# Attention inside tokens: wide products between small ones, and three mask steps on one engine

**Profiler page.** One profiled execution on the slowest core, in us unless ns is written; L12 is line 12 of the kernel. 1 busy time (PEld: TensorE's weight loads), 2 busy tenths in 40 slices (PEclk: granted clock), 3 DMA queues, 4 the chain that ended last, 5 costly groups with the idle time before them and its releaser, 6 DMA issues. The chain is left out here.

```text
span 2518.4 us, 39116 instructions
## 1 busy us (share of the span) xinstructions
PE 2372.2 (94%) x13576; PEld 2005.8 (80%) x13576; DVE 1446.6 (57%) x2894; ACT 1093.9 (43%) x2565; POOL 878.6 (35%) x894
## 2 busy tenths in 40 slices
PE   7999999999999999979999999799899979999977
PEld 5888888888888888758888888588678967888855
DVE  5666666666666666666666666532444255666644
ACT  4444444444444444455544444300134226566531
POOL 6333333333333323225343342222323025455432
PEclk9999999999999999989999999899896579999978
DMA  4111111100111110021111110110150020100011
GB/s 135 41 41 40 40 40 40 34 21 30 40 40 40 40 40 9 9 77 59 43 50 42 42 33 1 59 53 23 34 151 1 1 65 14 29 17 14 1 27 37
DMA packets 83903, 97.42 MB, mean 39 GB/s; under 512 B 9056, under 2 KB 60384, under 8 KB 83808
## 3 DMA queue, kind: packets, MB, share of 16 engines
q1 hardware_dynamic: 83808, 96.15, 12.8%
HBM read 89.84 MB, written 6.29 MB: 38 GB/s over the span
## 5 line engine op out<-in xcount | busy, mean ns | idle before, releaser
L107 PE MATMUL quad<-self_w_lo,self_hT_hi 128*128 128x512 f32 (+1 forms) x1024 | 353.4, 345 | 0.0
L109 PE MATMUL quad<-self_w_hi,self_hT_hi 128*128 128x512 f32 (+1 forms) x1024 | 346.4, 338 | 0.0
L108 PE MATMUL quad<-self_w_hi,self_hT_lo 128*128 128x512 f32 (+1 forms) x1024 | 345.9, 338 | 0.0
L392 POOL TENSOR_TENSOR self_ms<-self_ss,self_epsilon 128x4 f32<-128x4 f32 x128 | 69.0, 539 | 546.5 <-DVE self_ss L465 542.3
L108 PEld LDWEIGHTS quad<-self_w_hi,self_hT_lo 128*128 128x128 f32 x1024 | 195.1, 191 | 24.1
L107 PEld LDWEIGHTS quad<-self_w_lo,self_hT_hi 128*128 128x128 f32 x1024 | 195.0, 190 | 23.8
L109 PEld LDWEIGHTS quad<-self_w_hi,self_hT_hi 128*128 128x128 f32 x1024 | 194.9, 190 | 21.6
L543 ACT ACTIVATE self_sq<-self_tok 128x512 f32<-128x512 f32 x128 | 80.8, 631 | 292.1 <-DVE self_tok L458 292.1
L554 ACT ACTIVATE self_probs<-quad,self_nmax 128x256 f32<-128x256 f32 x256 | 121.6, 475 | 187.8 <-DVE self_nmax L474 187.8
L1522 POOL TENSOR_SCALAR latent_probs<-latent_probs,latent_rsum 128x320 f32<-128x320 f32 x128 | 137.6, 1087 | 171.7 <-DVE latent_rsum L1580 171.7
L604 PE MATMUL quad<-self_kT,self_qT 128*128 128x256 f32 x512 | 150.4, 381 | 3.6 <-ACT self_probs L554 2.8
(11 more groups left out here) (333 smaller groups left out, 6522.1 us busy)
## 6 DMA issues: line engine op xcount, KB each, us to landing
self_raw<-in_L_attn_Wq_dram SPq DMA_DIRECT2D x16, 512.0 KB, 3.8
self_raw<-in_L_attn_Wk_dram SPq DMA_DIRECT2D x16, 512.0 KB, 4.9
self_raw<-in_L_attn_Wv_dram SPq DMA_DIRECT2D x16, 512.0 KB, 5.8
self_raw_o<-in_L_attn_Wo_dram SPq DMA_DIRECT2D x16, 512.0 KB, 6.5
context_raw_q<-in_L_xattn_q_dram SPq DMA_DIRECT2D x8, 1024.0 KB, 5.5
context_raw_o<-in_L_xattn_o_dram SPq DMA_DIRECT2D x8, 1024.0 KB, 5.3
experts_raw<-in_L_experts_dram SPq DMA_DIRECT2D x8, 1024.0 KB, 5.3
latent_raw<-in_L_xattn_q_dram SPq DMA_DIRECT2D x4, 768.0 KB, 5.0
```

The costliest lines, as they stand in the source:

```text
L107: pe.matmul(out, a_hi, b_lo, start=start, stop=False)
L108: pe.matmul(out, a_lo, b_hi, start=False, stop=False)
L109: return pe.matmul(out, a_hi, b_hi, start=False, stop=stop)
```

**Old kernel.**

| | us |
|---|---|
| median of 3 runs (2512.19 to 2515.69) | 2515.59 |
| the profiled execution | 2520.16 |
| its span in the profile | 2518.4 |
| TensorE busy in the span | 2372.2 |
| stretch from the first scores step to the last weighing | 1884.7 to 2011.4 |
| granted TensorE clock, 1884.70 to 1917.63 | 0.76 |
| granted TensorE clock, 1917.63 to 2011.40 | 0.50 |

**Computes.**

```python
def _L1_attn_ref(hidden_states, wq, bq, wk, bk, wv, bv, wl, bl):
    B, S, E = hidden_states.shape
    H, D = (32, 16)
    q = (hidden_states @ wq.T + bq).reshape(B, S, H, D)
    k = (hidden_states @ wk.T + bk).reshape(B, S, H, D)
    v = (hidden_states @ wv.T + bv).reshape(B, S, H, D)
    scores = jnp.einsum('bshd,bstd->bsht', q, k) / np.sqrt(D)
    probs = jax.nn.softmax(scores, axis=-1)
    return jnp.einsum('bsht,bstd->bshd', probs, v).reshape(B, S, E)
```

**Change tried.** Between the small products, at every fourth of the 16 positions, TensorE now issues one 128 x 128 by 512 product on the weights that lie in the SBUF anyway; its result goes to a PSUM bank that is free or is overwritten, and nobody reads it. In a scores step these are 4, in a weighing step (two halves of the sequence) 8. The masked queries of blocks 0, 1 and 2 are made by GpSimd alone, all four batches; ScalarE makes its two batches from block 3 on. The two waits for the values move from ahead of scores 2 to the start of weigh 0.

```diff
+    SHARED = 3
+    WIDE_EVERY = 4
...
                     for b in range(B):
-                        if b not in ON_ACT:
+                        if m < SHARED or b not in ON_ACT:
                             out, source, own_rows = masked(m, b)
                             ins = pool.tensor_scalar(out, source, own_rows, None, ALU.mult)
...
                 def mask_queries(m):
-                    if m == 0:
-                        act.wait_ge(spread_loaded[0], 16 * B * QC * KC)
-                    if m >= RING:
-                        act.wait_ge(score_ready, m - 1)
+                    act.wait_ge(score_ready, m - 1)
...
-                    if m + RING < BLOCKS:
+                    if SHARED <= m + RING < BLOCKS:
                         mask_queries(m + RING)
...
-                mask_queries(0)
-                mask_queries(1)
...
-                    pe.wait_ge(queries_act, m + 1)
+                    if m >= SHARED:
+                        pe.wait_ge(queries_act, m - SHARED + 1)
                     pe.wait_ge(queries_pool, m + 1)
                     if m >= RING:
                         pe.wait_ge(shifted_ready, m - 1)
                     for i in range(BLOCK):
+                        if i % WIDE_EVERY == 0:
+                            wide_product(core.proj[0] if m > RING else core.outp[0])
...
+                def wide_product(out):
+                    pe.matmul(out[:, :], w.hi[:, 0, 0:P], w.hi[:, 0, :], start=True, stop=True)
...
                 def weigh(m):
+                    if m == 0:
+                        pe.wait_ge(proj_free, use_of(3, 0, 0) + RING)
+                        pe.wait_ge(v_moved, KC * HALVES)
                     pe.wait_ge(probsT_ready, m + 1)
...
                         for i in range(BLOCK):
+                            if i % WIDE_EVERY == 0:
+                                wide_product(core.proj[0])
...
-                pe.wait_ge(proj_free, use_of(3, 0, 0) + RING)
-                pe.wait_ge(v_moved, KC * HALVES)
                 for m in range(BLOCKS):
                     if m + RING < BLOCKS:
                         scores(m + RING)
```

**After the run.** New time over old: 1.0198, so slower.

The changed kernel takes 2564.97 us (median of 4 runs, 2559.78 to 2569.17) against 2515.64 us of the kernel before in the same session: 49 us more, a ratio of 1.0198 with a 95% interval of 1.0177 to 1.0219, so the kernel is slower, clear of the noise. The profiled execution has a span of 2562.9 us, 44.5 us more than the execution profiled before, whose 2520.16 us lay above the median there; TensorE is busy for 47.5 us more.

What follows compares the result with a forecast made beforehand. TensorE was taken as the bound at clock 0.50. A held clock gives 24 us, earlier third scores some 5, value moves 3 less four wide products in each of two scores steps: about 31 us, so 2484 us, range 2472 to 2520.

Steps and rivals of the forecast that it cites:

- That TensorE sets the pace in these steps, at half clock: Five scores and eight weighing steps, 1917.63 to 2011.40: TensorE busy for all 93.77 us at granted clock 0.50.
- That the clock would hold at 1.00: Same scores and weighing steps: wide products keep the clock at 1.00, about 70 us in place of 93.77.
- this other way out: Scores and weighing steps: wide products do not suffice, clock stays at 0.50, about 2543 us; slower given 0.31.
- What a wide product costs: Wide products in scores and weighing: about 0.23 us each at clock 1.00, 0.4 us at 0.50, as in the projections.
- its rival: Scores and weighing at clock 0.50: wide products add about 34 us, less some 6 us, about 2543 us; slower 0.31.
- What a held clock would have given: Scores steps about 4.7 us, weighing steps about 5.8 us at clock 1.00: 24 us less over five and eight steps.
- The earlier third scores and the earlier value moves: Third scores right after the projections: some 5 us; value projections without ScalarE masking ahead: 3 us, less wide products in two scores steps.

**Why the prediction was wrong.**

The main cause of the slowdown: the wide products did not hold TensorE's clock, and so nearly all of the 96 were additional work at 1.2 GHz. The granted clock from the first weighing to the last was 0.50 before and 0.50 after, and these steps, which hold 84 of the 96, took 142.6 us instead of 93.8 us. With the wide products taken out and the rest of the change kept, the kernel took 2508.07 us, less than before (2517.91 us in that session) and 57 us less than the changed kernel's 2564.97 us (59 us with each held against the kernel before of its own session).

- **That TensorE sets the pace in these steps, at half clock:** right. From the first weighing on it was busy all the time, 93.77 us before and 142.60 us after, so each added product went into the time in full.
- **That the clock would hold at 1.00, taken as the likelier case (the forecast of 2484 us rests on it):** this step failed. The clock was at 1.00 through the third scores step, with wide products from its start, and fell in the first weighing, at about 1919 us, also with wide products in it. Doubling and quadrupling the wide products did not change that: with one at each position the clock still read 0.50. With four back to back at each position it read 1.00 throughout, so dense streams can keep the clock up beside these small products, but that kernel took 2867.96 us. The argument for holding, that weighing is denser than scores and the steps alternate, had no row behind it, while the row that spoke against it (dense projections and small products mixed, and the clock at 0.50 thereafter) was in hand. The prediction named this other way out and gave a slower kernel 0.31.
- **What a wide product costs:** mis-sized, in the forecast and in its rival, the case of a clock that stays at 0.50. The rival took 0.4 us each, the stream as the projections show it, 34 us in all, and came to 2543 us; measured were 0.83 us in scores and 0.51 us in weighing, 49 us in all. In the projections the next weights load while a product streams. Between scores products, which use 64 rows, a product of 128 rows had its weights loaded only at its own start, and for 0.44 us of its stream none were loaded for the next. Cut to 64 columns it still cost 0.46 us there; cut to 64 rows, with all 512 columns, 0.39 us.
- **What a held clock would have given:** also too high. In the changed kernel's few groups (four positions with their wide product) that did run at 1.00, one of scores took 1917.08 - 1915.63 = 1.45 us, and one of weighing, for one half of the sequence, 1918.90 - 1918.10 = 0.80 us. An estimate from these, 5 x 4 x 1.45 + 8 x 8 x 0.80 = 80 us against the 93.8 us before, gives 14 us, where the forecast had 24.
- **The earlier third scores and the earlier value moves:** right without the wide products. The forecast was some 5 and 3 us; with the wide products left out the first weighing began 9 us earlier. In the changed kernel they used this up, and it began 0.5 us later than before: the 12 wide products ahead of it lengthened the stretch from the first scores step from 27.84 to 36.00 us, where the forecast took off four for each of two scores steps at 0.23 us.

**What to carry to other kernels.**

Work that is inserted to keep the clock up is real work, paid in full where TensorE is the bound; before building it, count what it costs at the low clock, in its place, and what would remain if it succeeded. The price of a product is not its stream alone: look whether its weights, and those of the product behind it, are loaded while something else streams, and keep the rows of neighbours alike. When a change bundles several parts, time the bundle without its boldest part: here the two small ones, the masks and the waits, gave 10 us together and the wide products lost 59.

**What the runs showed of the hardware.**

The clock did not rise for single 512-column products among the small ones, at every fourth, every second and every position, where it read 0.50, and did not fall when four stood together at each position, where it read 1.00. Nothing between one and four was tried.

The overlap of weight loads depended on rows. A load of 128 rows ran under a product of 128 rows in flight (in a weighing step of the changed kernel, the load at 1962.43 under the product that began at 1962.28). With the wide products of the scores steps cut to 64 rows, as the small ones there, the load for the next small product began at 1948.01, ahead of the wide product at 1948.05, and one small product started 0.03 us behind it. In the changed kernel, between a wide product of 128 rows and a small one of 64, 0.44 us passed without a load. The Trainium skill, in TensorE: Matmul & The Clock Gate, section The mechanism, says that a weight load is pulled ahead of products in flight when it goes to row groups that do not conflict, or to a background buffer, and in its list below, that loads overlap only when the row group differs. The trace agrees with the first sentence for neighbours of equal rows; the load of 128 rows under a product of 128 rows goes against the "only" of the second, and there the measurement decides.
